# One stretch of fp32r products per group in a three-stage pipeline: TensorE's and VectorE's order changed

**Profile.** How to read it: one execution, slowest core, us unless ns; L and a number is a source line. 1 busy time by engine, 2 the same in 40 slices (tenths; PEclk the granted TensorE clock), 3 DMA queues, 4 the chain that set the end, 5 groups by cost and what they waited for, 6 DMA issues and landing times. The chain is left out here.

```text
span 513.4 us, 13690 instructions
## 1 busy us (share of the span) xinstructions
PE 473.8 (92%) x4374; PEld 404.6 (79%) x4374; DVE 407.1 (79%) x1194; ACT 358.2 (70%) x885; POOL 342.9 (67%) x448
## 2 busy tenths in 40 slices
PE   2889999999999998999999998956899999999995
PEld 2578788887888887888886777754788888888885
DVE  1589988889999999989999972783688898898654
ACT  2767677777877776777777666625867867877752
POOL 1478987776757776576777556113887887887663
PEclk9999999999999999999999997978999999999999
DMA  6945476576747656565664485853103203301102
GB/s 205 305 156 159 128 224 184 168 223 160 224 131 210 171 162 199 136 189 171 183 195 127 124 210 116 156 199 123 42 0 83 74 11 83 81 4 42 41 1 82
DMA packets 77973, 70.39 MB, mean 137 GB/s; under 512 B 40000, under 2 KB 60752, under 8 KB 77392
## 3 DMA queue, kind: packets, MB, share of 16 engines
q1 hardware_dynamic: 77904, 69.54, 48.0%
HBM read 56.87 MB, written 12.65 MB: 135 GB/s over the span
## 5 line engine op out<-in xcount | busy, mean ns | idle before, releaser
L1742 POOL TENSOR_TENSOR sq_lo<-scan_x,sq_hi 128x512 fp32r<-128x512 f32 x63 | 82.6, 1312 | 33.7 <-ACT sq_hi L1714 33.7
L977 ACT COPY ctxT<-turn_ps 128x512 f32<-128x512 f32 x128 | 68.8, 590 | 31.3 <-PE turn_ps L734 29.9
L1706 ACT ACTIVATE relu<-fc_ps,fc_square 128x512 f32<-128x512 f32 x64 | 43.7, 683 | 31.5 <-PE fc_ps L1640 31.5
L1784 DVE SCALAR_TENSOR_TENSOR scan_x<-fc_ps,relu 128x512 f32<-128x512 f32 x64 | 43.8, 684 | 26.3 <-ACT relu L1706 25.8
L1172 POOL TENSOR_TENSOR hb_lo<-hbT,hb_hi 128x256 fp32r<-128x256 f32 x32 | 25.4, 794 | 48.9 <-ACT hb_hi L1053 48.9
L1636 PE MATMUL fc_ps<-xn_hi,fc_T 128*128 128x512 f32 x128 | 52.2, 408 | 1.6 <-DVE scan_x L1784 1.6
L734 PE MATMUL turn_ps<-ident,ctxn 128*128 128x128 f32 x352 | 48.4, 283 | 4.9 <-ACT ctxT L977 3.0
L1636 PE MATMUL fc_ps<-xn_lo,fc_T 128*128 128x512 f32 x128 | 51.3, 401 | 0.0
L1158 POOL TENSOR_TENSOR rstd<-ve,neg_half 128x1 f32<-128x1 f32 x64 | 35.2, 550 | 23.2 <-DVE ve L1405 18.3
L1164 POOL TENSOR_TENSOR proj_in<-proj_in,below 128x512 f32<-128x512 f32 x31 | 48.0, 1550 | 2.0 <-DVE below L1340 1.8
L734 PEld LDWEIGHTS turn_ps<-ident,ctxn 128*128 128x128 f32 x352 | 41.7, 146 | 5.9 <-ACT ctxT L977 3.5
(11 more groups left out here) (232 smaller groups left out, 1462.9 us busy)
## 6 DMA issues: line engine op xcount, KB each, us to landing
ctxn<-in_ctx SPq DMA_DIRECT2D x22, 1024.0 KB, 5.7
toeplitz<-in_ctx SPq DMA_DIRECT2D x10, 1024.0 KB, 5.5
resid<-in_x SPq DMA_DIRECT2D x32, 128.0 KB, 5.5
ctx_end<-in_ctx SPq DMA_DIRECT2D x32, 128.0 KB
gated_tokens<-gated SPq DMA_DIRECT2D x32, 128.0 KB, 6.0
scan_x<-gated_tokens SPq DMA_DIRECT2D x60, 64.0 KB, 4.8
out<-resid SPq DMA_DIRECT2D x7, 512.0 KB, 3.3
scan_quarters<-scan_x SPq DMA_DIRECT2D x3, 1024.0 KB, 4.8
```

Of the source, the lines that this page charges most:

```text
L977: act.copy(ctxT[:, b, :, 0:J - 1], turn_ps[b % 2][:, :].rearrange("p (k j) -> p k j", k=KD)).then_inc(ctxT_copied, 1)
L1706: act.activation(relu[m % 2], fc_ps[m % 2][:, :], ACT.Relu, scale=fc_square[:, m:m + 1]).then_inc(relu_done, 1)
L1742: pool.tensor_tensor(sq_lo[:, m, :], sq[m % SQ], sq_hi[:, m, :].bitcast(F32), ALU.subtract).then_inc(sq_lo_done, 1)
L1784: dve.scalar_tensor_tensor(out=sq[m % SQ], in0=fc_ps[m % 2][:, :], scalar=0.0, in1=relu[m % 2], op0=ALU.max, op1=ALU.mult).then_inc(sq_don ...
```

**Old kernel.**

| what | value |
|---|---|
| time, median of 3 runs | 514.91 us (512.95 to 515.99) |
| time of the profiled execution, its span | 515.85 us, 513.4 us |
| PE busy in the span | 473.8 us (92%) |
| DVE busy in the span | 407.1 us (79%) |
| ACT busy in the span | 358.2 us (70%) |
| POOL busy in the span | 342.9 us (67%) |

**Reference program.**

```python
x = x + _L0_xattn_ref(_layernorm(x), ctx, w_sim, b_sim, W_qv, b_qv)
# in _L0_xattn_ref, with hc = layernorm(x) and hq = ctx:
Sim = (hc @ w1)[:, :, None] + (hq @ w2)[:, None, :] + einsum('bid,bjd->bij', hc * w3, hq) + b_sim
hq_hat = einsum('bij,bjd->bid', softmax(Sim, axis=2), hq)
hc_bar = einsum('bi,bid->bd', softmax(max(Sim, axis=2), axis=1), hc)     # one row per batch
hcq = concat([hc, hq_hat, hc * hq_hat, hc * hc_bar]) @ W_qv + b_qv       # four products of 256 x 256
# then, with z = layernorm(x):
gated = z * sigmoid(z @ Wg.T + bg)
# ... a scan over the tokens and a feed-forward layer follow
```

**Patch.** On TensorE the product of hc moves from before context 2 and 3 to directly before the product of hb, and the turn of the next hc moves from behind the product of hb to directly behind the turn of z. A step then has one unbroken row of 30 fp32r matmuls (hc, hb, gate, hq, hcq) at its end. On VectorE `layer_norm1` is cut in two: `sums1` goes to the start of the step, `moments1` behind the gating. The state sum goes behind the hb multiplication, the weights' work behind hq, the hcq multiplication ahead of the row maxima, and the reciprocal of the row sums ahead of the gate's bias. No instruction is added or taken away.

```diff
--- before.py
+++ after.py
@@ -839,8 +839,6 @@
                         if g == 1:
                             pe.wait_ge(endsT_ready, 1)
                         pool_hc(g)
-                    if has_b and g > 1:
-                        project_hc(g)
                     if has_a:
                         turn_context(g, 2)
                         turn_context(g, 3)
@@ -858,6 +856,8 @@
                             pe.wait_ge(wgT_hi_ready, 1)
                             pe.wait_ge(wgT_lo_ready, 1)
                         turn_z(g - 2)
+                    if g + 1 < GROUPS:
+                        turn_hc(g + 1)
                     if has_b:
                         at_least(pe, hb_ready, g)
                         at_least(pe, hq_ready, g)
@@ -872,11 +872,9 @@
                                                       wg_place[:, e, c * P:(c + 1) * P], ident[:, :])
                             mm.then_inc(wg_turned, 1)
                             pe.wait_ge(wqv_lo_ready, 1)
-                            project_hc(g)
+                        project_hc(g)
                         at_least(pe, hb_hi_ready, g)
                         project((hb_hi, hb_lo), 3, hb_lo_ready, g)
-                    if g + 1 < GROUPS:
-                        turn_hc(g + 1)
                     if has_c:
                         sum_gate(g - 2)
                     if has_b:
@@ -1298,12 +1296,15 @@
 
             @block.vector
             def _(dve):
-                def layer_norm1(g):
+                def sums1(g):
 
                     dve.wait_ge(x_loaded[g % AHEAD], 16 * (g // AHEAD + 1))
                     own_waits(dve, ident_made)
                     at_least(dve, mv1_done, g)
                     dve.bn_stats(bn1[:, :], resid[:, g, :]).then_inc(bn1_done, 1)
+
+                def moments1(g):
+
                     own_waits(dve, ident_made)
                     at_least(dve, bn1_done, g + 1)
                     at_least(dve, hc_ready, g)
@@ -1386,6 +1387,8 @@
                     has_a, has_b, has_c = g < GROUPS, 1 <= g <= GROUPS, g >= 2
                     if g == 2:
                         dve.wait_ge(wg_placed, 1)
+                    if g + 1 < GROUPS:
+                        sums1(g + 1)
                     if has_c:
 
                         at_least(dve, projected, g - 1)
@@ -1403,12 +1406,10 @@
                         at_least(dve, mv2_done, g - 1)
                         at_least(dve, rstd2_done, g - 2)
                         dve.tensor_scalar(ve2[:, :], mv2[:, 1:2], EPS, None, ALU.add).then_inc(ve2_done, 1)
-                    if g + 1 < GROUPS:
-                        layer_norm1(g + 1)
                     if 3 <= g <= GROUPS:
                         gate(g - 3)
-                    if g > 1 and state_at_end(g - 1) is not None:
-                        state_sum(state_at_end(g - 1))
+                    if g + 1 < GROUPS:
+                        moments1(g + 1)
                     if has_b:
                         at_least(dve, pooled, g)
                         at_least(dve, hb_hi_ready, g - 1)
@@ -1418,13 +1419,14 @@
                                           hc_probT[o][:, 0, :, :].rearrange("p k (b t) -> p (k b) t", b=NB),
                                           feat_ps[:, 256:256 + KD * NB].unsqueeze(2).broadcast_to([P, KD * NB, L]),
                                           ALU.mult).then_inc(hb_ready, 1)
+                    if g > 1 and state_at_end(g - 1) is not None:
+                        state_sum(state_at_end(g - 1))
                     if has_c:
                         at_least(dve, rstd2_done, g - 1)
                         at_least(dve, z_ready, g - 2)
                         dve.tensor_scalar(nmr2[:, :], mv2[:, 0:1], rstd2[:, 0:1], -1.0, ALU.mult, ALU.mult).then_inc(nmr2_done, 1)
                     if g + 1 < GROUPS:
                         normalise1(g + 1)
-                    weights(g)
                     if has_b:
 
                         at_least(dve, attended, g)
@@ -1432,8 +1434,16 @@
                         at_least(dve, hq_turned, g - 1)
                         dve.scalar_tensor_tensor(out=hq[:, :], in0=ctx_end[o][:, :], scalar=prob[o][:, J - 1:J],
                                                  in1=att_ps[:, 0:D], op0=ALU.mult, op1=ALU.add).then_inc(hq_ready, 1)
+                    weights(g)
                     if g + 1 < GROUPS:
                         dot1(g + 1)
+                    if has_b:
+
+                        at_least(dve, hq_turned, g)
+                        at_least(dve, hcq_hi_ready, g - 1)
+                        at_least(dve, hcq_lo_ready, g - 1)
+                        turned = feat_ps[:, 0:D].rearrange("p (k t) -> p k t", k=KD)
+                        dve.tensor_tensor(hcqT[:, :, :], turned, hc_probT[o][:, 0, :, :], ALU.mult).then_inc(hcqT_ready, 1)
                     if has_a:
 
                         at_least(dve, scored, g + 1)
@@ -1441,13 +1451,6 @@
                         at_least(dve, best_ready, g)
                         dve.tensor_reduce(neg_max[:, :], score_ps[:, 0:J], AX.X, ALU.max, negate=True
                                           ).then_inc(neg_max_ready, 1)
-                    if has_b:
-
-                        at_least(dve, hq_turned, g)
-                        at_least(dve, hcq_hi_ready, g - 1)
-                        at_least(dve, hcq_lo_ready, g - 1)
-                        turned = feat_ps[:, 0:D].rearrange("p (k t) -> p k t", k=KD)
-                        dve.tensor_tensor(hcqT[:, :, :], turned, hc_probT[o][:, 0, :, :], ALU.mult).then_inc(hcqT_ready, 1)
                     if has_c:
                         at_least(dve, zT_hi_ready, g - 1)
                         at_least(dve, gate_summed, g - 2)
@@ -1487,16 +1490,17 @@
                         dve.tensor_reduce(proj_scale[:, :], proj_in[:, :, :], AX.X, ALU.add, apply_absolute_value=True
                                           ).then_inc(sums_done, 1)
                         scales(dve, proj_scale[:, :], HID, slice(MT, MT + KD), 2)
-                    if has_c:
-                        at_least(dve, gate_summed, g - 1)
-                        at_least(dve, tanh_done, g - 2)
-                        dve.tensor_tensor(gate_in, gate_ps[:, 0:D], bg_all[:, :], ALU.add).then_inc(gate_in_ready, 1)
                     if has_a:
                         at_least(dve, exp_done, g + 1)
                         at_least(dve, prob_ready, g)
                         at_least(dve, prob_turned, g - 1)
                         at_least(dve, hq_ready, g - 1)
                         dve.reciprocal(row_rec[:, :], row_sum[:, :]).then_inc(row_rec_ready, 1)
+                    if has_c:
+                        at_least(dve, gate_summed, g - 1)
+                        at_least(dve, tanh_done, g - 2)
+                        dve.tensor_tensor(gate_in, gate_ps[:, 0:D], bg_all[:, :], ALU.add).then_inc(gate_in_ready, 1)
+                    if has_a:
                         at_least(dve, row_rec_ready, g + 1)
                         dve.tensor_scalar(prob[p][:, :], score_ps[:, 0:J], row_rec[:, 0:1], None, ALU.mult
                                           ).then_inc(prob_ready, 1)
@@ -1510,7 +1514,8 @@
                     if g >= GROUPS:
                         gate(g - 2)
 
-                layer_norm1(0)
+                sums1(0)
+                moments1(0)
                 dve.wait_ge(masks_made, 2)
                 dve.tensor_copy(own_ps, own_batch[:, :]).then_inc(masks_made, 1)
                 normalise1(0)
```

**After the run.** New time over old: 0.9894, so faster.

The changed kernel takes 510.15 us (median of 12 runs, 508.88 to 511.96) against 515.87 us for the kernel before, timed beside it (12 runs, 512.95 to 519.16): a ratio of 0.9894, with a 95% interval of 0.9870 to 0.9917. It is faster by 5.7 us, 1.1%. The spans of the profiled executions are 506.9 and 513.4 us.

The account below looks back on a forecast made before the run. Stage 1 was taken as bound by TensorE, VectorE close behind. The 0.23 us slot plus 0.05 less 0.05 gave 0.2 to 0.25 us for about 30 groups, 6 to 7.5 us: 508 us, range 501 to 515.

Parts of the forecast that it names:

- The slot: Stage 1, TensorE before the gate's first weight load: waiting for zT_lo, 0.23 us a group to be saved.
- Fewer changes into fp32r: TensorE in stage 1: two fewer changes into fp32r products a group, perhaps 0.05 us saved.
- New waits: TensorE at the turns of z and hq, wanted about 0.7 us earlier: some 0.05 us lost a group.
- the statistics' place and the weights' work: VectorE: sums start before the last product's wait and hq precedes weights' work, so hq comes some 0.3 us earlier.
- The prediction's way to the other side: VectorE becomes the limit, weights' work delaying zT_lo and hq_lo: 0.2 us in 30 groups, about 521 us; slower 0.12.

**Why the prediction was right.**

**The main cause.** An ordinary group of stage 1 is TensorE's work, one instruction behind the other, and one wait that its busy time hides: before the gate's product TensorE stood for 0.25 us of each 8.90 us group until VectorE had made the low part of the turned z (zT_lo). From the turn of hq on, VectorE needed 1.40 us to reach it, and TensorE had 1.15 us of work in between. The change puts the hc product's 0.71 us into that place and takes the turn of hc (0.22 us) out: 1.64 us of work. VectorE now needs 1.73 us, since its row maxima moved in between, so 0.09 us of wait is left. This gives 0.16 of the 0.22 us by which a group became shorter. With the turn of hc put back behind the product of hb TensorE has 1.86 us of work there, the wait is gone, a group takes 8.59 us and the kernel 507.82 us. So the wait is the main cause, and the changed kernel still leaves a part of it.

**The slot.** The prediction named this slot, called it a wait for zT_lo though the profile put it down to issue, and gave it 0.23 us. The mechanism was right and the size was 0.16 us. The step that failed is small: it took zT_lo to come about as early as before or earlier, and so the slot to close fully. But VectorE's multiplication of hcq starts only when the turn of hq is done, and the row maxima (0.42 us) now stand behind it instead of filling the time in front, so that zT_lo comes 0.33 us later after that turn than before. VectorE's new order with TensorE's old one shows what that costs: 526.47 us, with a wait of 0.58 us.

**Fewer changes into fp32r.** The prediction gave two fewer of them 0.05 us a group together, from no row. With the turn of hc put back between the hb product and the gate, so that the row of 30 matmuls is broken, the kernel took 507.82 us and a group 8.59 us, no slower than the unbroken 8.68; the break itself costs 0.02 us. What did come is about 0.06 us a group at the place that the hc product left: pooling, the product, and turning contexts 2 and 3 took 0.45 + 0.73 + 1.07 us from load to load with the product in between (2.24 before rounding), and 0.36 + 0.71 + 1.11 = 2.18 us with the product elsewhere. The step from the 4-column pooling matmuls is 0.08 us shorter into a turn than into the fp32r product, but 0.04 us of that comes back in the turns behind it. Whether the kind of the product or something else makes it was not tried: no run put the hc product back there with all else of the change in place. So taking the hc product out of the transposes may have brought up to 0.06 us of the 0.22, and the unbroken row as such, in the words that describe the change, is not what makes the kernel faster.

**New waits, because everything comes 0.7 us earlier.** The prediction saw z and hq as the next to be waited for and gave this 0.05 us a group. That was right only thanks to VectorE's new order. TensorE's new order alone took 514.61 us against 515.44 for the kernel before beside it: its wait at the gate was gone, and 0.20 us of wait for z had taken its place, with 0.13 us at the turn of hq in every second later group. Putting only the statistics of the first norm (0.43 us) back behind those of the second cost 0.27 us of wait for z in each group and 518.32 us. The prediction named both the statistics' place and the weights' work, but counted them for hq; it is the path from the last product over x1, the second norm and z that needs the new order, and the statistics' place is the part that counts. With the weights' work put back in front of hq the ordinary groups stayed at 8.68 us, and one late group lost 0.73 us at the turn of hq. The prediction's way to the other side, weights' work that delays zT_lo by 0.2 us in each group, came in one group of 28 (0.27 us of wait at the gate there for 0.09). The places of the state sum and of the reciprocal were not tried alone.

**Two things that the sum left out.** One helped: the early hc product sometimes waited for its low part, which GpSimd made late when it also had a fill of 0.96 us to do (0.57 us in each of two groups, about 0.1 us in four more). With the product 3.5 us later in the step, these waits are gone. One hurt: in four groups VectorE's normalisation of hc takes 1.70 to 2.55 us instead of 0.41, beside a long GpSimd operation. It was slow in the same four before (1.40 to 2.22 us), but it now starts 0.33 us earlier against that operation and so lasts that much longer, and before only the turn of hq, behind it on VectorE, waited for it. The rows of the changed kernel's timeline:

```profile
51.89 1.71 DVE L1321 TENSOR_SCALAR hc<-resid,mv,rstd 128x256 f32<-128x256 f32 x1
51.93 1.52 POOL L1162 TENSOR_TENSOR proj_in<-proj_in,below 128x512 f32<-128x512 f32 x1 [0.38 <-DVE below L1341]
...
53.66 0.20 PEld L761 LDWEIGHTS side_ps<-ident,hc 128*128 128x128 f32 x2 [0.79 <-DVE hc L1321]
```

TensorE waits here for the turn of hc, which had been far behind the hc multiplication before (it came at 55.07, the multiplication ended at 53.68). Two of these groups went from 9.46 and 9.49 us to 9.85 each; the other two did not get longer (9.46 to 9.44, and 11.04 to 10.30). The Trainium skill, page "SBUF — State Buffer", section "SBUF: two separate sides", says that a GpSimd operation and a VectorE operation that is in a 2-port mode or has two SBUF inputs share one port pair as an exclusive lock, held for a whole instruction, while the other "fully blocks". The traces agree as far as they go: hc's record ends 0.15 us after GpSimd's in all four groups of both kernels, whether it started 0.29 us after that operation (before) or 0.04 us ahead of it (changed). They do not tell the mode of the hc instruction, and no run here took the overlap away, so the lock as the cause is not shown.

**The sum.** Predicted: 0.2 to 0.25 us for each of about 30 groups, 6 to 7.5 us, to 508 us. Measured: 0.22 us in 23 ordinary groups, 5.7 us on the whole kernel, to 510.15 us. The size per group was right partly by luck: a slot taken too large (0.23 for 0.16) met a step taken too small (0.05 for 0.06) and waits taken too pessimistically (0.05 for 0). Of the 2 us by which the time is above 508, about 1 us is the kernel before, at 515.87 us in 12 runs and not at the 514.91 us of the 3 runs that the prediction started from.

**What to carry to other kernels.**

When two engines pace each other, count for each hand-over how long the one takes to deliver and how much work the other has in between; a move of independent work into the gap is worth the missing part and no more, here 0.16 us for a product of 0.71 us. Moving work behind a hand-over brings everything before it forward, so the path that feeds the earlier steps must be shortened with it: either engine's new order alone gave 514.61 and 526.47 us, both together 510.15 us.

Look for such a wait in the weight loads' starts, not in the matmuls' busy time. The Trainium skill, page "Perfetto Trace Analysis", section "Identifying the Most-Contended Engine", says that matmul busy time is not a good measure of how close a kernel is to its limit, and names the achieved share of peak and the busy share of the weight loads instead. The trace agrees on the first: PE was busy for 39.9 of 40 us in a stretch with 0.25 us of waiting in every group. The busy time of the weight loads is only a little better here, 34.27 to 35.23 us in one stretch and 33.81 to 34.07 in the next, for 2 to 3% more matmuls; it was their starts that showed the wait.

**What the runs showed of the hardware.**

- A wait can be put down to "issue" though it is a wait for another engine: the gate's load came 0.12 us after the end of zT_lo in every one of 22 groups, under that name.
- Going from an fp32r product to a transpose costs 0.02 us at most in the starts of the loads (0.71 to 0.73 us against 0.70 to 0.71 to the next product), and going from a transpose to a product nothing that these rows show (0.22 us for two turns either way). From the 4-column pooling matmuls the next load starts 0.08 us later where it is an fp32r product's than where it is a transpose's (0.45 and 0.36 us), of which 0.04 us is lost again in the transposes.
- VectorE's normalisation of hc, 0.41 us alone, ended 0.15 us after a GpSimd operation of 1.5 to 2.4 us that it met, in four groups of each of the two kernels, whichever of the two records started first.
- The granted clock fell to 0.50 for 3.4 or 6.8 us (1.2 GHz) for 3.4 or 6.8 us of stage 1 in six of eight profiled executions, during a wait of TensorE or within a microsecond after it, and stayed at 1.00 after equally long waits in others (2.85 us between matmuls in the changed kernel, against 2.31 us ahead of a fall where VectorE alone made zT_lo earlier). The group behind that fall took 12.97 us for 10.83, of which 0.65 us was a longer wait.
